# Two 16-head attention stages: a loop over pairs of sequences becomes straight code for all sequences

### Which function is being tuned?

```python
x = x + attn_a0(layernorm(x))     # layer 0: 16 heads of 8 channels, causal, with biases
x = x + ffn0(layernorm(x))        # layer 1: mixture of 8 experts
x = x + attn_b0(layernorm(x))     # layer 2: attention in a window
x = x + ffn0(layernorm(x))        # layer 3
x = x + attn_a1(layernorm(x))     # layer 4: 16 heads of 8 channels, rotary, not causal
x = x + ffn1(layernorm(x))        # layer 5
x = x + attn_b1(layernorm(x))     # layer 6: gated delta rule
x = x + ffn1(layernorm(x))        # layer 7

def attn_a1(x, wq, wk, wv, wo):   # layer 4; layer 0 has biases and a causal mask in place of rope
    xq, xk, xv = x @ wq.T, x @ wk.T, x @ wv.T      # split into 16 heads of 8
    scores = einsum('bqhd,bkhd->bhqk', rope(xq), rope(xk)) / sqrt(8)
    out = einsum('bhqk,bkhd->bqhd', softmax(scores), xv)
    return out @ wo.T
```

### What was edited?

The loop is gone from both attention stages: `sequences` writes out all 19 bodies on every engine. All waits are now on constants, so the register instructions go, and with them the `waited` semaphore and its increments. No transfer, product or buffer is added or removed, and the order of the work on each engine stays the same.

```diff
         def misc_base(b):
-            before = sum(len(misc_uses(Part(None, n))) for n in range(-2, b.off))
-            return before if b.i is None else b.i * (2 * NM) + before
+            return sum(len(misc_uses(Part(None, n))) for n in range(-2, b.off))
...
         def sequences(body, eng):
-            for n in range(-2, LOOPED.start):
-                body(eng, Part(None, n))
-            with eng.Fori(0, len(LOOPED) // 2) as i:
-                body(eng, Part(i, LOOPED.start))
-                body(eng, Part(i, LOOPED.start + 1))
-            for n in range(LOOPED.stop, B + 1):
+            for n in range(-2, B + 1):
                 body(eng, Part(None, n))
...
                     sp.wait_ge(parts_out, b.at(32, 96))
-                    sp.sem_inc(waited, 1)
                     if b.exp:
                         sp.wait_ge(scores, b.at(SLOTS, SLOTS // 2))
-                        sp.sem_inc(waited, 1)
...
                     pool.wait_ge(exp_done, b.at(SLOTS, u + 1))
-                    pool.sem_inc(waited, 1)
```

More of the change, by code:

```diff
@@ L234, in attention16 @@
         masked, mask_step = s.sem("masked"), s.sem("mask_step")
-        rec_ready, waited = s.sem("rec_ready"), s.sem("waited")
+        rec_ready = s.sem("rec_ready")
         bias_step, biased_x = s.sem("bias_step"), s.sem("biased_x")
@@ L266, in misc_uses @@
             return sorted(uses, key=lambda e: e[0])
-        LOOPED = range(2, B - 2)
-        NM = len(misc_uses(Part(None, 2)))
         def misc_base(b):
-            before = sum(len(misc_uses(Part(None, n))) for n in range(-2, b.off))
-            return before if b.i is None else b.i * (2 * NM) + before
+            return sum(len(misc_uses(Part(None, n))) for n in range(-2, b.off))
         def misc_index(b, what):
@@ L407, in split @@
                         pool.wait_ge(misc_free, misc_index(b, (("Q", "K")[j],)) + 1)
-                        if b.i is not None or b.off > -2:
+                        if b.off > -2:
                             pool.wait_ge(parts_out, b.at(32, 64))
-                            pool.sem_inc(waited, 1)
                         chained(nc.gpsimd.tensor_copy(parts[:, j, 0], v))
@@ L508, in loads_before @@
                 n = (b.off + 1) // 2 + 1
-                return 16 * HALF_LOADS * n if b.i is None else b.i * (16 * HALF_LOADS) + 16 * HALF_LOADS * n
+                return 16 * HALF_LOADS * n
             def exp_free(b, u):
@@ L612, in keep_heads @@
                 if j >= 2:
-                    act.wait_ge(misc_full, misc_index(Part(b.i, b.off + k), ("HEADS", j - 2)) + 1)
-                elif b.i is not None or b.off > 0:
-                    turn = b if j == 1 else Part(b.i, b.off - 1)
+                    act.wait_ge(misc_full, misc_index(Part(None, b.off + k), ("HEADS", j - 2)) + 1)
+                elif b.off > 0:
+                    turn = b if j == 1 else Part(None, b.off - 1)
                     act.wait_ge(misc_full, misc_index(turn, ("HEADS", j + 2)) + 1)
```

### What does the profiler show before the change?

One profiled execution on the slowest core, in us unless ns is written; L12 is line 12 of the kernel. 1 busy time (PEld: TensorE's weight loads), 2 busy tenths in 40 slices (PEclk: granted clock), 3 DMA queues, 4 the chain that ended last, 5 costly groups with the idle time before them and its releaser, 6 DMA issues. The chain is left out here.

```text
span 5511.3 us, 186623 instructions
## 1 busy us (share of the span) xinstructions
PE 4172.1 (76%) x73116; PEld 2470.6 (45%) x73118; DVE 3132.5 (57%) x7528; ACT 2314.7 (42%) x4473; POOL 1806.2 (33%) x2620
## 2 busy tenths in 40 slices
PE   3888888619259999998193599999966889996565
PEld 1333333319225555555182133333334678984223
DVE  4555555434346666664343577777757645513887
ACT  1444444305135555553051166666654523312443
POOL 2333333140455555552404332222201223312442
PEclk9888877759679999998596599999987789997777
DMA  2111111211100000001011111111101221153001
GB/s 67 46 38 42 47 39 38 68 33 53 46 11 2 2 2 2 2 2 32 30 53 47 43 44 42 42 45 42 36 2 38 75 60 45 27 162 102 23 23 33
DMA packets 252941, 218.54 MB, mean 40 GB/s; under 512 B 63683, under 2 KB 221316, under 8 KB 252550
## 3 DMA queue, kind: packets, MB, share of 16 engines
q1 hardware_dynamic: 244358, 196.20, 11.6%
q0 software_dynamic: 8192, 16.79, 1.0%
HBM read 139.24 MB, written 73.14 MB: 39 GB/s over the span
## 5 line engine op out<-in xcount | busy, mean ns | idle before, releaser
L700 DVE TENSOR_REDUCE l_M<-l_max_bank 128x1 f32<-128x512 f32 (+3 forms) x2048 | 1101.0, 584 | 704.7 <-PE l_max_bank L503 445.1
L659 ACT ACTIVATE l_probs<-l_exp_bank 128x1024 f32<-128x1024 f32 (+3 forms) x1024 | 876.9, 864 | 808.3 <-PE l_exp_bank L518 792.9
L497 PE MATMUL l_max_bank<-l_KS,l_QS 48*128 48x512 bf16 (+3 forms) x2048 | 649.5, 378 | 213.6 <-DVE l_M L700 153.4
L482 PE MATMUL l_out_bank<-l_probs,l_V 128*32 128x256 f32 (+2 forms) x6144 | 561.3, 446 | 27.7 <-ACT l_heads_out L617 15.5
L518 PE MATMUL l_exp_bank<-l_QS,l_KS 49*128 49x512 bf16 (+3 forms) x2048 | 473.5, 368 | 13.4 <-ACT l_probs L659 13.3
L497 PEld LDWEIGHTS l_max_bank<-l_KS,l_QS 48*128 48x128 bf16 x2048 | 166.3, 96 | 686.1 <-DVE l_M L700 566.0
L399 POOL TENSOR_SCALAR_AFFINE_SELECT l_probs<-l_probs 128x256 f32<-128x256 f32 x512 | 206.7, 407 | 623.4 <-ACT l_probs L659 614.2
L1853 DVE TENSOR_REDUCE l_M<-l_max_bank 128x4 f32<-128x512 f32 x256 | 175.5, 686 | 170.8 <-PE l_max_bank L1667 170.7
L883 POOL DMA_INDIRECT l_back<-main_sorted_out,l_index x128 | 121.8, 952 | 438.2 <-issue 413.0
L440 POOL TENSOR_TENSOR l_qk<-l_qk,l_cos 128x512 f32<-128x512 f32 x32 | 40.7, 1271 | 607.8 <-ACT l_rot L635 607.8
L1508 POOL TENSOR_TENSOR l_rms<-l_rms,l_minus_half 128x20 f32<-128x20 f32 x64 | 226.1, 3532 | 12.4 <-POOL l_rms L1505 12.2
(11 more groups left out here) (419 smaller groups left out, 10227.6 us busy)
## 6 DMA issues: line engine op xcount, KB each, us to landing
l_parts_dram<-l_parts SPq DMA_DIRECT2D x64, 384.0 KB, 2.5
l_fir_band<-in_dr_short_dram SPq DMA_DIRECT2D x16, 1024.0 KB, 5.6
l_fir_band<-in_dr_long_dram SPq DMA_DIRECT2D x16, 1024.0 KB, 8.1
l_QS<-l_parts_dram SPq DMA_DIRECT2D x128, 96.0 KB
l_KS<-l_parts_dram SPq DMA_DIRECT2D x128, 96.0 KB
l_kqv_dram<-l_in_out SPq DMA_DIRECT2D x16, 768.0 KB, 3.6
l_core_ring<-l_kqv_dram SPq DMA_DIRECT2D x48, 256.0 KB, 3.2
l_rows<-main_sorted_in SPq DMA_DIRECT2D x152, 64.0 KB, 1.8
```

The source lines that it names most:

```text
L482: last = nc.tensor.matmul(out_bank[STRIP * h:STRIP * (h + 1), q0:q1], V[:, par, kb, 4 * j + h, :], probs[:, 2 * kb + h // 2, h % 2, q0:q1] ...
L497: return nc.tensor.matmul(max_bank[:, g, 0:W[t]], QS[64 * g:64 * g + ROWS, to, i, t * P:(t + 1) * P], KS[64 * g:64 * g + ROWS, to, i, 0:W[ ...
L659: nc.scalar.activation(probs[:, n, :, Q0[kb]:T], exp_bank[:, u % 2, :, Q0[kb]:T], ACT.Exp, scale=float(D) ** -0.5).then_inc(exp_done, 1)
L700: nc.vector.reduce_max(M[:, j % 2, col:col + 1], max_bank[:, g, 0:W[t]], AX.X)\
```

### What were the times without the change?

| what | value |
|---|---|
| time of the kernel before, median of 3 runs | 5468.37 us (5467.44 to 5485.16) |
| span of the profiled execution, first to last instruction | 5511.3 us |
| layer 0 in the profile, first product of the maxima to last exponential | about 75 to 1033 us |
| layer 4, the same | about 3101 to 4052 us |
| busy share of the span: PE, DVE, ACT, POOL | 76%, 57%, 42%, 33% |

### What was expected?

PE was taken to bound layer 4's steps, with loop branches making it fetch code again. Gains of 29.3 us in layer 4 and 36 in layer 0, 65 in all, took 5468 to 5403 us; range 5375 to 5441.

### What happened to the run time?

The edit saved 1.2% of the run time.

The changed kernel takes 5406.25 us in the median of four runs (5389.74 to 5422.22), the kernel before 5470.84 us beside it (5467.44 to 5485.16). The ratio is 0.9882, with a 95% interval of 0.9854 to 0.9911: 65 us less, between 49 and 80.

The account below looks back on a forecast made before the run.

Parts of the forecast that it names:

- Layer 4: Layer 4's eleven steps, five with a branch, fall from 639.8 to 610.5 us without branches: 29.3 us gained.
- The register instructions: Register instructions and waits on them in both loops are hidden behind PE: nothing taken, up to 2.4 us either way.
- The jumps in layer 0: Layer 0's five branch steps become like the other six, the low clock being the branch's consequence: 36 us gained.
- The increments of `waited`: Increments run by SP and POOL in both stages; a shorter POOL chain is not seen at a step's end: nothing taken.
- Only the stall goes: Rival: layer 0's low clock stays, so it gives only 14 us and the time is 5425 us; chance 0.12.
- The clock stays up: Rival: without stalls nothing pulls PE's clock down in layer 0, which gives 64 us; time 5375 us; chance 0.13.
- The refetch moves: Rival: a later layer's loop starts fetching its code again on ACT; time 5403 to 5441 us, chance 0.10.
- Straight code does not come in time: Rival: PE's 114 code packets in both layers each come late, costing 415 us; time 5818 us, chance 0.04.
- No change: Rival: the long stall is the profile's making, ten branches cost 2 us in timed runs; time 5466 us, chance 0.06.
- The base: Whole kernel: the gain from the profiled span of 5511.3 us carries over unchanged to the median, 42.9 us lower.

Follow-up runs that it names:

- e7: The kernel before, unchanged, profiled a second time; 5467.49 us in one execution.
- e2: Against the kernel before, only layer 4 written out straight, layer 0 keeps its loop; 5453.6 us, ratio 0.9963.
- e5: Against the kernel before, PE alone written out in both layers, the other engines keep their loops; 5474.29 us, ratio 0.9983.
- e10: ACT alone keeps its loop in both layers, all other engines straight; 5452.15 us, ratio 0.9971 to the kernel before.
- e12: ACT alone in loops of one pass, with register waits but no jump taken, other engines straight; 5428.96 us, ratio 0.9918 to the kernel before.
- e1: Against the kernel before, only layer 0 written out straight, layer 4 keeps its loop; 5432.15 us, ratio 0.9911.
- e3: Against the kernel before, six loops of one pass in each layer, which the build resolved to constants without registers; 5392.91 us, ratio 0.9864.
- e11: The changed kernel with layer 2's window attention written out straight too; 5367.6 us, ratio 0.9822 to the kernel before.
- e6: PE alone keeps its loop in both layers, the other engines written out; 5454.71 us, ratio 0.9966 to the kernel before.

### Why was the prediction right, and where it was not?

*The total.* 65 us were forecast and 65 came (5403 against 5406.25). It is right as a sum; one of its steps failed, and errors in two others made up for it, so it is luck that the sums meet so closely.

*Layer 4.* 29.3 us were forecast. The windows give 639.8 - 614.2 = 25.6, or 22.4 against e7, and e2 has 20 in timed runs (9 to 32). The mechanism held: no step of 61 us is left, and of the eleven steps none without a jump or an added stall was granted less than 1.00 in any kernel. The term was a little too large because a straight step takes 55.8 us, not 55.5. The two written-out steps of the earlier trace rows hid this: they are 55.3 and 55.7 us, and the first stands at the layer's start. A difference of 0.3 us is in every kernel where PE has straight code in this layer, and in none where PE loops; the eleven steps make 3.3 us of it. What causes it was not tried.

*The register instructions.* This is the step that failed. "I take nothing" was read from layer 4, where PE is busy for 95% and hides them, and carried over to layer 0, where PE is busy for only 533 of 651.9 us. In layer 0 all seven profiles in which ACT waits on registers lie between 631.8 and 662.0 us, and all seven in which it waits on constants between 594.1 and 611.4. The single steps differ too: of the 33 in e5, e10 and e12 none was granted 1.00 and nine took 61 us at 0.75, while of the 44 in the changed kernel, e1, e3 and e11 eleven took 50.8 us at 1.00 and one 61 us. e10 and e12 show that it takes no late instruction after a jump, and no jump at all. Directly the waits cost little: the step of e12 read above lost 0.3 us with half of its waits on registers, which makes 3 to 7 us of eleven steps, as an estimate. The rest comes with the clock, 0.84 in e12 where the changed kernel has 0.91. That the later waits are why the clock falls more often is what the series suggests; it is not shown, and no run separates the two.

*The jumps in layer 0.* 36 us were forecast. By the timed ratios e6 lacks 0.9966 - 0.9882 = 0.84% to the changed kernel, 46 us, of which the windows of layer 4 explain 636.0 - 614.2 = 22; so PE's loop is worth some 24 us in layer 0. e12 lacks 0.9918 - 0.9882 = 0.36%, 20 us, for the registers. The two make 44, and e1 has 49 (35 to 62) for the layer. Each of the two is uncertain by some 20 us. The profiles give another way to them: before, e7 and e2, where PE and ACT loop, have 657 us in the mean, e5, e10 and e12, where of these two only ACT keeps its registers, 633, and the changed kernel, e1, e3 and e11, where neither does, 603. That is 24 us for PE's loop and 30 for ACT's registers. PE's part seems to be its jumps: in e6 the steps with one take 63.1, 57.9, 56.7, 56.9 and 56.9 us, those that follow them 51.4 to 52.3. Its own register instructions were not tried alone. So the term for the jumps was about 12 us too large and layer 4's some 4 to 9, and the registers' nothing was too small by 20 to 30. The steps without a branch in the earlier trace rows, which I took as the measure of straight code, had register waits themselves; the 50.8 us steps of the changed kernel show that they were not it.

*The increments of `waited`.* Nothing was taken for them, and that held: e3 still has them and none of the loops, and agrees with the changed kernel in both layers.

*The rivals.* "Only the stall goes" had 14 us for layer 0, and e1's 35 to 62 rule it out. "The clock stays up" had 64 us for layer 0: the profiles show 58 to 64, the timed runs less. "The refetch moves" happened on queue 14 and cost nothing that layer 2's time shows (1063.3 us, and 1062.0 and 1060.9 before), while in layer 4 the same 20 packets stood beside a late ACT; packets alone are no price. "Straight code does not come in time" is out: in layer 4 all eleven steps take 55.8 us. "No change" is out, as the timed runs have the gain too. The 108 ns that the Trainium skill, "Advanced Engine Details and Errata", section "Control Flow Timing", gives for a compare-and-branch spoke for it; here e6's jumps on PE have a median of 3472 ns and cost layer 4 its whole loss.

*The base.* I carried the gain from a span of 5511.3 us over to the median without a correction. e7 shows that this was sound: 39 of the 42.9 us between them lay in layers 1 and 3, outside the change.

*Left open:* ACT's filter instructions of layer 6, from the first to the last, took 150.9 us in the changed kernel's profile and 142.5 in e7. They took 134.0 in e12, so I take it for a difference between executions; its cause was not tried.

### What carries over to other kernels?

When a loop costs, look at all its parts on each engine: the stalls after one jump lie beside each other, so removing one engine's share may give nothing, and removing all of them gives the whole. A cost that is hidden in a stage where one engine is full is not thereby hidden in a stage where engines wait for each other; price it in each stage on its own. Where steps differ with the granted clock, compare steps at the same clock first, and use timed runs for the rest, since one profile there is one draw.

### What was not expected of the hardware?

A wait of ACT on a register began its exponential 0.08 to 0.09 us later than one on a constant, and in layer 0, where ACT had such waits, the eleven steps took 631.8 us at a clock of 0.84 instead of 594.0 at 0.91. An ACT loop of the same form seems to be fetched again at one place and not at another: after a jump in layer 4 of e10 ACT was idle for 5.76 us with no semaphore late, and queue 14 carried 38 packets in the eleven steps, against 18 where all engines are straight; in layer 0 ACT was on time after its jumps, with 19 packets against 21. What decides it was not tried. Straight code of nineteen bodies came in without a late step in layer 4, where all eleven took 55.8 us: 38 packets on queue 8 in the eleven steps of either layer of the changed kernel.
